# Attention of a decoder layer: another order of TensorE's steps, weighting three quads behind the scores, and later keys' probabilities set to zero by GpSimd

## What was changed

TensorE's order is one string for each quad now. A and B are the score halves, W is the weighing, the other letters are entries of the ring. Weighing lies three quads behind the scores instead of two, and `probs` has four buffers. No mask products are added to scores; GpSimd sets the probabilities of later keys to zero after the exponentials, and a query block's last weighing waits for that. GpSimd's three steps on a weight unit are placed one by one behind these selections. The wait for a stack of queries and keys stands at its head's first piece.

```diff
-LAG = 2
+LAG = 3
 NPROBS = LAG + 1
+WEIGHTS_BEHIND = (1, 1, 2, 0)
...
-PLACES = (("", "wd", "w"), ("w", "w", "nw"), ("", "ww", "w"), ("d", "w", "w"), ("", "ww", "Fwp"),
-          ("", "wn", "w"), ("w", "d", "w"), ("w", "n", "w"), ("qMT", "wd", "nw"), ("", "ww", "wp"))
+STEPS = ("ABwwW", "wAwdBwW", "wAwBnWw", "ABwwWw", "AdwBwW",
+         "wnWAwBnF", "wqABwwWwd", "AwWwB", "ApMTBwnW", "AdpBwWw")
+IN_PLACE = ("A", "B", "W")
...
         @block.gpsimd
         def _(pool):
+            def hide_later(h, qb):
+
+                quad = h * NQUAD + LAST_QUAD[qb]
+                for half in range(2):
+                    (_, a, _), (_, b, _) = halves_of(LAST_QUAD[qb])[half]
+                    at = half * 2 * QB + a
+                    pool.wait_ge(exp_done, 2 * quad + half + 1)
+                    blocks = probs[:, quad % NPROBS, at:at + 2 * (b - a)].rearrange("p (k n) -> p k n", k=2)[:, :, 0:P]
+                    nc.gpsimd.affine_select(out=blocks, in_=blocks, compare_op=ALU.is_ge, fill=0.0,
+                                            base=0, pattern=[[0, 2], [1, P]], channel_multiplier=-1).then_inc(later_hidden, 1)
...
+            done = 0
             for h in range(H):
...
+                for qb in range(NQ):
+                    hide_later(h, qb)
+                    for _ in range(WEIGHTS_BEHIND[qb]):
+                        u = done // 3
+                        if done < 3 * H and (u < h or u == h and h > 0 or qb == 2):
+                            split_weights(u, done % 3)
+                            done += 1
...
-                diagonal = k0 == qb * TPQ
                 for group, (j, at, w) in enumerate(halves_of(s)[half]):
                     kt = k0 + j
                     used = group_rows(group, MROW + 1)
...
-                if diagonal:
-                    for part, b in enumerate((GROUP, P)):
-                        for group, (j, at, w) in enumerate(halves_of(s)[half]):
-                            copy, used = hide_half(group, part), group_rows(group, GROUP)
-                            mm = nc.tensor.matmul(scores[half][:, at:at + b], ident16[used, copy],
-                                                  hide_queries[used, copy, 0:b], start=False, stop=part == 1)
-                            if part == 1:
-                                mm.then_inc(scores_ready, 1)
+                    nc.tensor.matmul(scores[half][:, at:at + w], kstack[used, slot, kt * P:(kt + 1) * P],
+                                     qstack[used, slot, (qb + 1) * QB - w:(qb + 1) * QB],
+                                     start=True, stop=True).then_inc(scores_ready, 1)
...
-                pe.wait_ge(exp_done, 2 * quad + 2)
                 first, last = k0 == 0, s == LAST_QUAD[qb]
+                if last:
+                    pe.wait_ge(later_hidden, 2 * (h * NQ + qb) + 2)
+                else:
+                    pe.wait_ge(exp_done, 2 * quad + 2)
...
                 for s in range(NQUAD):
...
+                    for x in STEPS_OF[h][s]:
+                        if x not in IN_PLACE:
+                            through_ring([x])
+                        elif x == "W":
+                            if h * NQUAD + s >= LAG:
+                                weigh(*divmod(h * NQUAD + s - LAG, NQUAD))
+                        else:
+                            half = "AB".index(x)
+                            if (s, half) == (0, 0):
+                                pe.wait_ge(max_in, h * MAX_DMAS + MAX_DMAS)
+                            scores_half(h, s, half)
+                            given[:] = [w for _, _, w in halves_of(s)[half]]
```

More of the change, by code:

```diff
@@ L108, in deal_pieces @@
         left.setdefault(kind_of(n), []).append(n)
-    dealt = [[[x if x in OTHERS else left[x].pop(0) for x in place] for place in places] for places in PLACES]
+    dealt = [[x if x in OTHERS or x in IN_PLACE else left[x].pop(0) for x in steps] for steps in STEPS]
     assert not any(left.values())
@@ L114, with steps_of, step @@
 DEALT = deal_pieces()
-EARLY_PIECES = [x for s in EARLY_QUADS for place in DEALT[s] for x in place if x not in OTHERS]
-def ring_of(h):
-    def entry(s, x):
+EARLY_PIECES = [x for s in EARLY_QUADS for x in DEALT[s] if x not in OTHERS and x not in IN_PLACE]
+def steps_of(h):
+    def step(s, x):
+        if x in IN_PLACE:
+            return x
         kind, ahead = OTHERS[x] if x in OTHERS else ("piece", 2 if s in EARLY_QUADS else 1)
         return (kind, h + ahead, 0 if x in OTHERS else x)
-    return [[[y for y in (entry(s, x) for x in place) if 0 <= y[1] < H] for place in places] for s, places in enumerate(DEALT)]
-RING = [ring_of(h) for h in range(H)]
+    return [[y for y in (step(s, x) for x in steps) if y in IN_PLACE or 0 <= y[1] < H] for s, steps in enumerate(DEALT)]
+STEPS_OF = [steps_of(h) for h in range(H)]
 RING_END = [("fold", H - 1, 0), ("turn", H - 1, 0)]
-ENTRIES = [x for quads in RING for places in quads for place in places for x in place] + RING_END
+ENTRIES = [x for quads in STEPS_OF for steps in quads for x in steps if x not in IN_PLACE] + RING_END
 ENTRY_AT = {x: e for e, x in enumerate(ENTRIES)}
@@ L133 @@
 LAST_PIECE = {g: e for e, (kind, g, _) in enumerate(ENTRIES) if kind == "piece"}
+FIRST_PIECE = {g: e for e, (kind, g, _) in reversed([*enumerate(ENTRIES)]) if kind == "piece"}
 VFIRST = NT - 5
@@ L261, in project @@
             attn, values, qstack, kstack, ident16, hide_keys, partial, X, neg_max, max_row,
[L262 removed]
+            zeros16, ones16, fold, w_scale, stack_in, max_in):
     es = ExitStack()
@@ new lines, in _ @@
+            done = 0
+            for h in range(H):
+                for qb in range(NQ):
[5 more added lines that the diff above has]
+                            done += 1
+                    if (h, qb) == (0, 1):
+                        for g in range(NQ):
+                            tiles = slice(g * TPQ, (g + 1) * TPQ)
+                            nc.gpsimd.tensor_tensor(res[:, tiles], res[:, tiles],
+                                                    bo_rows[:].rearrange("p (o d) -> p o d", o=1).broadcast_to([P, TPQ, D]),
+                                                    ALU.add).then_inc(biased, 1)
@@ L697, in _ @@
+            assert done == 3 * H
             pool.wait_ge(biased, NQ)
@@ L814, in _ @@
             for h in range(H):
-                pe.wait_ge(max_in, h * MAX_DMAS + MAX_DMAS)
                 for s in range(NQUAD):
[L817 to L821, removed]
-                        given[:] = [w for _, _, w in halves_of(s)[half]]
-                        through_ring(RING[h][s][half])
-                    if h * NQUAD + s >= LAG:
-                        weigh(*divmod(h * NQUAD + s - LAG, NQUAD))
-                    through_ring(RING[h][s][2])
+                    for x in STEPS_OF[h][s]:
[4 more added lines that the diff above has]
+                                weigh(*divmod(h * NQUAD + s - LAG, NQUAD))
+                        else:
+                            half = "AB".index(x)
[3 more added lines that the diff above has]
+                            given[:] = [w for _, _, w in halves_of(s)[half]]
             for s in range(NQUAD - LAG, NQUAD):
```

61 lines of the change are left out of this document (25 added, 36 removed).

## The program it belongs to

```python
q = (x @ wq + bq).reshape(B, S, H, Dh).transpose(0, 2, 1, 3)   # k and v alike
scores = jnp.einsum('bhqd,bhkd->bhqk', q, k) / jnp.sqrt(jnp.float32(Dh))
causal = jnp.tril(jnp.ones((S, S), dtype=bool))
scores = jnp.where(causal[None, None], scores, jnp.float32(-jnp.inf))
attn = jax.nn.softmax(scores, axis=-1)
out = jnp.einsum('bhqk,bhkd->bhqd', attn, v)
```

## Baseline

| | us |
|---|---|
| median of 3 runs (lowest, highest) | 838.39 (837.57, 839.48) |
| the profiled execution's own time | 840.59 |
| its span in the profile | 838.9 |
| mean granted TensorE clock | 0.984 |

### Profiler output for the unedited kernel

One profiled execution on the slowest core, in us unless ns is written; L12 is line 12 of the kernel. 1 busy time (PEld: TensorE's weight loads), 2 busy tenths in 40 slices (PEclk: granted clock), 3 DMA queues, 4 the chain that ended last, 5 costly groups with the idle time before them and its releaser, 6 DMA issues. The chain is left out here.

```text
span 838.9 us, 19596 instructions
## 1 busy us (share of the span) xinstructions
PE 783.6 (93%) x7434; PEld 496.9 (59%) x7435; DVE 559.2 (67%) x1072; ACT 512.3 (61%) x756; POOL 303.8 (36%) x226
## 2 busy tenths in 40 slices
PE   5899899999999999999998797889999999999994
PEld 1367344444443444444433585778888888877883
DVE  4575699999999999999980496973333333222395
ACT  4441687778887877788879487254444444343543
POOL 5040595555333355554550112132333333301121
PEclk9999799999999999999999999999999999999998
DMA  8783343334444443334232598452222222221362
GB/s 295 131 214 152 113 152 108 103 123 133 143 151 152 152 132 109 105 133 139 106 115 114 209 398 214 150 190 65 77 75 75 75 75 75 76 58 52 102 195 76
DMA packets 68362, 111.47 MB, mean 133 GB/s; under 512 B 39485, under 2 KB 49918, under 8 KB 63934
## 3 DMA queue, kind: packets, MB, share of 16 engines
q1 hardware_dynamic: 63134, 93.36, 35.7%
q0 software_dynamic: 4816, 16.65, 6.0%
q10 hardware_dynamic: 336, 0.40, 0.4%
HBM read 66.60 MB, written 32.37 MB: 118 GB/s over the span
## 5 line engine op out<-in xcount | busy, mean ns | idle before, releaser
L172 DVE TENSOR_REDUCE partial<-ring 128x1 f32<-128x512 f32 (+3 forms) x510 | 312.8, 670 | 24.2 <-PE ring L154 18.8
L709 ACT ACTIVATE probs<-scores 128x1024 f32<-128x1024 f32 (+1 forms) x320 | 270.5, 902 | 69.6 <-PE scores L747 36.9
L1284 ACT ACTIVATE hid<-turned 128x512 f32<-128x512 f32 (+1 forms) x112 | 65.6, 586 | 160.7 <-PE turned L1445 130.9
L154 PE MATMUL ring<-kstack,qstack 48*128 48x512 f16 (+1 forms) x581 | 156.4, 354 | 2.4 <-DVE partial L172 0.2
L774 PE MATMUL acc<-probs,values 128*32 128x512 f32 (+2 forms) x1472 | 156.6, 496 | 0.5 <-ACT acc_sb L714 0.3
L1470 PE MATMUL ops<-weights,work 128*128 (+1 forms) x1320 | 148.9, 273 | 2.7 <-DVE work L1685 1.4
L1445 PE MATMUL turned<-mats,weights 128*128 128x256 f16 (+1 forms) x1344 | 143.6, 262 | 3.2 <-DMA mats<-attn 2.2
L747 PE MATMUL scores<-qstack,kstack 49*128 49x512 f16 (+3 forms) x640 | 135.1, 352 | 7.2 <-ACT probs L709 5.9
L1685 DVE TENSOR_TENSOR work<-hid,work 128x512 f16<-128x512 f32 (+1 forms) x112 | 76.8, 690 | 94.9 <-ACT work L1289 94.8
L1470 PEld LDWEIGHTS ops<-weights,work 128*128 128x128 f16 x1320 | 128.4, 98 | 18.9 <-issue 3.8
L684 POOL TENSOR_TENSOR a_w_in<-a_w_in,w_scale 128x2304 f32<-128x2304 f32 x16 | 64.4, 4027 | 202.6 <-DMA a_w_in<-w_all 202.6
(11 more groups left out here) (203 smaller groups left out, 742.5 us busy)
## 6 DMA issues: line engine op xcount, KB each, us to landing
a_w_in<-w_all SPq DMA_DIRECT2D x16, 1152.0 KB, 9.1
w_split_d<-a_w_out SPq DMA_DIRECT2D x16, 1152.0 KB, 5.7
weights<-w_split_d SPq DMA_DIRECT2D x6, 2048.0 KB, 19.8
weights<-w_split_d POOLq DMA_DIRECT2D x3, 2048.0 KB, 12.1
qstack<-q_split SPq DMA_DIRECT2D x72, 64.0 KB, 2.7
kstack<-k_split SPq DMA_DIRECT2D x72, 64.0 KB, 2.8
weights<-by_token SPq DMA_DIRECT2D x8, 512.0 KB, 7.6
attn<-xT SPq DMA_DIRECT2D x4, 512.0 KB, 7.4
```

The costliest lines, as they stand in the source:

```text
L154: mm = nc.tensor.matmul(bank[:, at:at + w], qstack[rows, slot, t * P:(t + 1) * P], kstack[rows, slot, c:c + w], start=True, stop=not diagonal)
L172: return nc.vector.tensor_reduce(out=found[:, places[0]:places[-1] + 1:step], in_=bank[:, 0:WIDTH[n]].rearrange("p (k w) -> p k w", k=len( ...
L709: nc.scalar.activation(probs[:, quad % NPROBS, at:at + w], scores[half][:, first:first + w], ACT.Exp, scale=QK_SCALE).then_inc(exp_done, 1)
L1284: nc.scalar.activation(h32, hps[b].rearrange("p (j n) -> p j n", n=TW)[:, :, 0:w], ACT.Silu, scale=1.0 / WSCALE).then_inc(silu_done, 1)
```

## A guess before measuring

VectorE was taken to bound the heads, with 21.6 us of work and 2.15 of waits each. Heads 0.55 us shorter gave -7.2 over 13, ends -0.2, total -7.4: from 838.39 to 831.0 us, range 820.5 to 842.5.

## Timing with the edit

Run time went down by 1.6%.

The changed kernel took 824.64 us (median of 4, 824.55 to 827.29), the kernel before 837.98 beside it (835.94 to 839.48): a ratio of 0.984, with an interval of 0.982 to 0.987. The forecast was 831.0 in a range of 820.5 to 842.5. Direction and range hold, the size doesn't: -7.4 us were forecast and -13.3 came. The spans of the two profiled executions differ by 838.9 - 822.9 = 16.0. The profiled execution took 824.61.

What follows compares the result with a forecast made beforehand.

Steps and rivals of the forecast that it cites:

- the fold: Late in a head: VectorE waits 0.73 us, with the 0.26 final maximum done inside, and 0.1 more for dependencies.
- step 5: Quad 5 of a head: VectorE waits 0.26 us, with only two pieces between two weighings, then scores.
- the walk through the head: One head of the new order, step by step: VectorE's waits sum to 1.54 us, the head to 23.0.
- The row of maxima: Between a head's row and the next head's scores: TensorE waits 0.1 to 0.6 us for its transfer, costing 0.2 a head.
- Step 8: Quad 8 of a head: VectorE waits 0.16 us.
- step 9: Quad 9 of a head: VectorE waits 0.04 us, behind a full weighing.
- steps 1 and 4: Quads 1 and 4 of a head: VectorE waits 0.03 and 0.04 us.
- step 3: Quad 3, beginning a query block: VectorE waits 0.09 us, as the copy of the last sums sits behind exponentials.
- None of this is on VectorE's path except where TensorE is late: Mask products in a head: dropping 32 frees 0.6 us of TensorE, their loads stood in the shadow of other work.
- Rival (a): Only the unavoidable waits remain, as TensorE's freed time fills the ring: head 22.4 us, 821 in all; chance 0.14.
- The cover is the third quad of lag: GpSimd's selections: weighing three quads behind hides them; without it each us of GpSimd delay is one of TensorE.
- Start: Attention's first quads: a low-clock stretch a third longer loses 1.5 us, a third shorter gains as much; taken as 0.

Runs made afterwards that it cites:

- masks_kept: The changed kernel with TensorE's mask products kept and GpSimd as before, so without its selections; 835.17 us, ratio 0.9961.
- fetch_shifted: masks_kept with 64 tiny products ahead of the first head, moving TensorE's instruction count by 128; 835.96 us in one run.
- pair_moved: The changed kernel with quad 9's pair of 256-column pieces exchanged for a whole piece of quad 7; 827.22 us, ratio 0.986.
- zeros_only: The old order with lag of two, but with GpSimd's selections and no mask products; 839.43 us, ratio 0.9999.
- no_zeros: The changed kernel without GpSimd's selections, so later keys' probabilities stay in and the result differs; 823.57 us in one run.
- lag2: The changed kernel with weighing two quads behind the scores instead of three; 842.98 us, ratio 1.0037.
- after_again: The changed kernel, unchanged, measured and profiled once more; 825.23 us, ratio 0.983.
- row_last: The changed kernel with the row of maxima formed in quad 9 instead of 8, some three pieces later; 875.31 us in one run.

## Looking back

### Why the prediction was right in sign and short in size

**The mechanism held.** VectorE bounds the heads, its work of 21.6 us stays, and the change pays by taking waits of the ring away. But the head of 22.73 is only 0.03 above the 22.7 under which the prediction had called itself wrong, and its forecast was 23.2. Of the forecast's marks these came: the largest wait at the fold (though .41, not .6 to .7), none above 0.1 at steps 1 and 2, GpSimd between 13 and 15 us, no weighing's wait for it that counts, and four weighings of 3.33 us (some 3.4 forecast) behind the last scores. The wait behind step 5's weighing and the one of a head's first scores did not come. On TensorE's timeline of the changed kernel, for the earlier trace rows:

```profile
446.20 0.33 PE L772 MATMUL scores<-qstack,kstack 49*128 49x384 f16 x2 [0.44 <-ACT probs L735]
446.78 3.33 PE L792 MATMUL acc<-probs,values 128*32 128x512 f32 x36 [0.25 <-ACT acc_sb L740]
```

**The step that failed is the walk through the head**, in its largest terms. 0.47 us a head were too much, times 13 = 6 us, which is the whole difference between the -7.2 forecast for the heads and their -13.0. By term:

*The row of maxima*, +0.2, was 0. The 2.8 us of landing that I took as its price were a coincidence of the kernel before: an instruction packet beside the row in every head. With 449 TensorE instructions a head instead of 513, the packet wanders, and comes near the row in three heads of thirteen, of which one is longer by 0.04. That it does is luck as far as the prediction goes, which counted no instructions. Where the packet kept its place, in masks_kept, the mean head is 23.42 and not the 23.26 of fetch_shifted, so the row cost 0.16: about the 0.2 forecast. DMA to landing at the row of maxima in the changed kernel, in a usual head and at 175 us, and the one wait between 109 and 420 us:

```profile
DMA to landing us min/median/max: 1.7/1.7/1.8
...
DMA to landing us min/median/max: 2.1/2.5/2.8
...
PEld scores L772 <- DMA qstack<-max_row: 0.2, 1, 0.2
```

That one is the longer head of the second sums above, by 0.04 us. The queues of the first 2.5 us behind the row show the packet there (176.1 to 178.6) and not in the usual head (289.8 to 292.3):

```profile
q8 instruction: 1, 0.02, 3.0%
q1 hardware_dynamic: 64, 0.01, 2.7%
...
q1 hardware_dynamic: 64, 0.01, 2.5%
```

The row over the whole run, 1.7/2.2/3.4, had said that another value was possible; I used it only upwards.

*Step 5*, .26, was .03. I had the piece behind the short weighing wait for the scores ahead of it. TensorE's timeline of the changed kernel shows it start beside the longer score tile, 0.07 behind:

```profile
303.85 0.75 PE L792 MATMUL acc<-probs,values 128*32 128x320 f32 x12
304.53 0.39 PE L772 MATMUL scores<-qstack,kstack 49*128 49x512 f16 x2
304.60 0.38 PE L160 MATMUL ring<-kstack,qstack 48*128 48x512 f16 x1
304.75 0.33 PE L772 MATMUL scores<-qstack,kstack 49*128 49x384 f16 x2
```

*Step 8*, .16, was 0. *The fold* was .41 where .57 stood; it has 1.00 of products (305.27 to 306.27) as forecast, and what covers it is larger: VectorE still has 0.82 us of reductions at 305.27, where the forecast's own sum (1.40 less 0.73) had 0.67.

*Too small* were step 9 (.04, measured .19, most likely for the copy that pair_moved pointed to) and steps 1 and 4 (.03 and .04, .08 each). I had put ScalarE's copy into step 3 alone.

**"None of this is on VectorE's path except where TensorE is late".** Right for the old order, where zeros_only gives exactly 0. In the new order the same products cost .53 us a head of VectorE's time, nearly all of the 0.6 of TensorE's, as the waits that grew in masks_kept show. The condition was named and not priced: the walk, made without the products, held their gain and didn't say so. Rival (a) is the case in which TensorE's freed time fills the ring, and the truth lies between it (22.4) and the forecast (23.2), at 22.73. The Trainium skill, "TensorE: Matmul & The Clock Gate" (LDWEIGHTS), prices a load by its columns; the estimate from it would have given TensorE 1.7 us more back for the loads. No run here shows that: a head became shorter by 0 in the old order and by .53 in the new.

**"The cover is the third quad of lag"** was wrong. GpSimd needs no cover (zeros_only, no_zeros, lag2); its selection of 2 x 128 columns takes 0.41 us, where 0.57 was my bound. GpSimd's timeline and the page's group:

```profile
295.43 4.57 POOL L704 TENSOR_TENSOR a_w_out<-a_w_in,a_w_out 128x2304 f16<-128x2304 f32 x1
299.94 0.77 POOL L689 TENSOR_SCALAR_AFFINE_SELECT probs<-probs 128x256 f32<-128x256 f32 x2
...
L689 POOL TENSOR_SCALAR_AFFINE_SELECT probs<-probs 128x256 f32<-128x256 f32 x128 | 51.6, 409 | 160.5 <-ACT probs L735 160.5
```

The second block's selections do stand behind the 4.57 us step, as forecast, and still end in time. What the third quad is worth, 1.04 us a head, lies with ScalarE's queue and with which weighing stands at step 5 (lag2).

**The ends.** Start: forecast 0 within 1.5, measured -2.2 in the pair of profiles. 0.5 of it stands ahead of attention already, as TensorE's first scores show (before, the changed kernel, after_again):

```profile
87.99 0.37 PE L747 MATMUL scores<-qstack,kstack 49*128 49x512 f16 x2 [1.09 <-PEq L267]
...
87.50 0.37 PE L772 MATMUL scores<-qstack,kstack 49*128 49x512 f16 x3 [0.94 <-PEq L272]
...
89.12 0.37 PE L772 MATMUL scores<-qstack,kstack 49*128 49x512 f16 x3 [0.94 <-PEq L272]
```

From there to the first row of maxima before takes 21.9 us, the changed kernel 20.1 and after_again, the same program, 22.2. What differs is the low stretch of the clock (0.50, the 1.2 GHz level) near 91 us: 6.8 us here, 10.2 in before and in after_again. So the stretch is worth 2.1 us, and with the same 10.2 the change gains nothing at the start. Whether the change makes the stretch shorter stays open: it lasted 10.2 in all three profiles of the old order, and 6.8 in seven of the nine of the new one. Sums of two windows and VectorE's row, first of the changed kernel, then of after_again:

```profile
91.00:94.00 3.00, 3.00 (x16) 1.15 (x16) 3.00 (x6) 2.42 (x4) 1.11 (x3) 0.50 1.00 418
97.00:101.00 4.00, 4.00 (x41) 1.77 (x38) 3.88 (x7) 2.41 (x4) 4.00 (x3) 0.95 0.01 4
```

```profile
97.00:101.00 4.00, 4.00 (x20) 0.93 (x18) 2.57 (x5) 2.86 (x4) 4.00 (x3) 0.50 0.01 4
...
111.36 0.27 DVE L876 TENSOR_SCALAR max_row<-ring 16x128 f16<-16x128 f32 x1
```

By the Trainium skill, "TensorE: Matmul & The Clock Gate" (Part 1, the clock gate), the half clock is the default and activity lifts it, so a less busy start would have come to full clock later. The runs don't show that: the order that the prediction called idler there has the shorter stretch in seven profiles of nine, and the same program has both. Without the start, 13.0 + 1.3 - 0.5 = 13.8 us are the change's own, near the 13.3 of the medians. The head behind the thirteen gave 1.3, not 0.3: as much as each of the others and a little more. The last head's exponentials end 23.39 us behind the row against 23.42 before, so the forecast -0.9 was 0: ScalarE still waits for scores, now ahead of other quads. The tail from there to the last reciprocal grew from 5.00 to 5.64 us, +0.6 for the +1.0 forecast.

### What to carry to other kernels

Removed work is worth what the order around it lets it be: the same 32 products cost 0 in one order of steps and 0.5 us a head in another, and the order and the lag each lost time alone. So price a change of several parts for the state that they leave together, and price a freed engine's time at every place where the bounding engine waits for it. And before a DMA's landing is used as a price, look at what else was in its queues at that moment: a value that repeats in every iteration may still be a coincidence of the iteration's length.

### What the runs showed of the hardware

An instruction packet (16384 bytes, 0.96 us of one DMA engine in before's window) comes once for each 256 TensorE instructions: 26 came from 112 to 420 us in masks_kept with its 513 instructions a head, 23 in the changed kernel with 449, and at 513, twice 256 and one more, the packet keeps its place. A small transfer that meets it lands about 0.7 us later (median 2.4 against 1.7, masks_kept and fetch_shifted). At 513 instructions an iteration it hits the same transfer each time, or, shifted by 128 instructions, never.

The length of the low-clock stretch at the start of attention differs between executions of one program, 6.8 or 10.2 us, with 2.1 us of time on it; what decides it stays open. And waits of TensorE for a late row can cost more than their own length. In row_last the granted clock fell to 0.50 behind such waits in eight heads, and was 0.963 over the whole run against 0.984. It fell behind all four waits of 2.7 us and behind four of the ten of 1.4 us; behind the other six it stayed at 1.00.
